# Experts' first product by channel, with W1 stationary in f32 and fetched per tile; the second product split into two f32r parts throughout

### What does this kernel compute?

```python
logits = xf @ gate_w.T                        # xf: 1024 x 256
vals, idx = lax.top_k(logits, 2)
wts = jax.nn.softmax(vals, axis=-1)
h = silu(jnp.einsum('td,efd->tef', xf, w1))   # w1: 8 x 1024 x 256
eo = jnp.einsum('tef,edf->ted', h, w2)        # w2: 8 x 256 x 1024
out = jnp.einsum('ted,te->td', eo, combine)   # combine: the two wts at the chosen experts
```

### What was edited?

The first product has W1 stationary and the transposed tokens moving, in plain f32, so its result is already channel by row and the eight transposes of the inner values are gone. No parts of W1 and of the input are made. W1 is no longer kept in SBUF: the sync engine fetches 1 MB from DRAM for each tile into one of two buffers, once the first product of two tiles before is done. W2 of all eight experts is loaded early, where W1 was, and the late loads during the last sequence are gone; the buffers of the earlier stages that lay over W2 lie over the space of the old W1. The second product takes all eight chunks in f32r parts; the parts of W2 are in two buffers, those of the inner values in one, made from SBUF after the SiLU.

```diff
-        w1s = sb("w1s", [P, NE, KD, FF])
+        spare = sb("spare", [P, NE, KF * D])
...
+        w1 = [spare[:, i, :].rearrange("p (k f) -> p k f", k=KD) for i in range(2)]
...
-        w1_hi = split("w1_hi", [P, 2, KD, FF], "dense")
-        w1_lo = split("w1_lo", [P, 2, KD, FF], "dense", at=2 * KD * FF)
+        w2_parts = split("w2_parts", [P, 2, 2, KF, D], "dense")
...
-        xT_hi = split("xT_hi", [P, 2, KD, P], "h")
-        xT_lo = split("xT_lo", [P, 2, KD, P], "x")
-
-        w2_hi = split("w2_hi", [P, KS, D], "x", at=HALF * D)
-        w2_lo = split("w2_lo", [P, KS, D], "dense", at=free)
-        hsT_hi = split("hsT_hi", [P, KS, P], "xres_h1T")
-        hsT_lo = split("hsT_lo", [P, KS, P], "x", at=(TILES - HALF) * D)
+        xT = h[:].rearrange("p a (k t) -> p a k t", t=P)
+
+        KH = KF // 2
         hs = xhT[:, :]
-        hsT = xres_h1T[:, :].rearrange("p (k t) -> p k t", k=KF)
+        hs_parts = [split("hs_hi", [P, KF * P], "xres_h1T"), split("hs_lo", [P, KF * P], "x", at=HALF * D)]
+
+        def w2_half(q, part, n):
+            return w2_parts[:, q, part, n * KH:(n + 1) * KH, :].rearrange("p f d -> p (f d)")
+
+        def hs_half(part, n):
+            return hs_parts[part][:, n * KH * P:(n + 1) * KH * P]
...
+        pH = [(pG, pY0), pW]
...
-                sp.dma_start(w1s[:, e], d["w1T"][e].rearrange("(k p) f -> p k f", p=P)).then_inc(s["ld_w1"], 16)
-            for e in range(LATE0):
-                sp.dma_start(w2s[:, e], d["w2T"][e].rearrange("(k p) n -> p k n", p=P)).then_inc(s["ld_w2a"], 16)
+                sp.dma_start(w2s[:, e], d["w2T"][e].rearrange("(k p) n -> p k n", p=P)).then_inc(s["ld_w2"], 16)
...
-                if last:
-                    sp.wait_ge(s["y_ps"], NH * BATCH)
-                    for e in (1, 2):
-                        late(e)
-                    sp.wait_ge(s["g_ready"], 2 * BATCH)
-                    for e in (3, 4, 5):
-                        late(e)
-                    sp.wait_ge(s["ssq_ps"], BATCH)
-                    sp.wait_ge(s["o_ps"], BATCH)
-                    late(7)
...
+            def fetch_w1(t, par):
+                if isinstance(t, int) and t < 2:
+                    sp.wait_ge(s["y_ps"], NH * BATCH)
+                else:
+                    sp.wait_ge(s["hid_ps"], 2 * (t - 1))
+                e = expert_of(sp, t)
+                matrix = d["w1T"][bass.ds(e, 1)].rearrange("e (k p) f -> p (e k) f", p=P)
+                if isinstance(t, int) and t == 0:
+                    for columns, landed in ((slice(0, FF // 2), s["w1_first"]), (slice(FF // 2, FF), w1_in[0])):
+                        sp.dma_start(w1[0][:, :, columns], matrix[:, :, columns]).then_inc(landed, 16)
+                else:
+                    sp.dma_start(w1[par], matrix).then_inc(w1_in[par], 16)
+
+            sp.wait_ge(s["tile_ready"], 1)
+            for t in range(MIN_TILES // 8 + 1):
+                fetch_w1(t, t % 2)
+            store_base(LASTB)
+
+            def fetch_body(t, par, m):
+                fetch_w1(t, par)
+            tiles_from_3(sp, fetch_body)
...
-            def round_w1(t, par, first):
-
+            def round_w2(t, par, e, n):
+
+                at = slice(n * KH, (n + 1) * KH)
+                act.copy(w2_half(1 - par, 0, n), w2s[:, bass.ds(e, 1), at, :].rearrange("p e k d -> p (e k d)"))\
+                    .then_inc(s["w2_hi_ready"], 1)
+
+            def hidden(t, par, n, first):
+
+                act.wait_ge(s["hid_ps"], 2 * t + n + 1)
+                if not first:
+                    act.wait_ge(s["hs_ready"], 2 * (t - 1) + n + 1)
+                act.activation(hs[:, n * 512:(n + 1) * 512], pH[par][n][:, :], ACT.Silu).then_inc(s["hid_ready"], 1)
+
+            def round_hs(t, n, first):
+
+                act.wait_ge(s["hid_ready"], 2 * t + n + 1)
+                if not first:
+                    act.wait_ge((s["half_ps"], s["eo_ps"])[n], t)
+                act.copy(hs_half(0, n), hs[:, n * 512:(n + 1) * 512]).then_inc(s["hs_hi_ready"], 1)
+
...
+            def body(t, par, m):
                 e = expert_of(act, t)
-                if not first:
-                    act.wait_ge(s["hid_ps"], 2 * (t - 1))
-                for k in range(KD):
-                    act.copy(w1_hi[:, par:par + 1, k], w1s[:, bass.ds(e, 1), k]).then_inc(s["w1_hi_ready"], 1)
-
-            def x_T(t, par):
-                act.wait_ge(s["xg_T"], t + 1)
-                act.copy(xT_hi[:, par].rearrange("p k t -> p (k t)"), tA[:, 0:KD * P]).then_inc(s["xT_hi_ready"], 1)
-
-            def round_w2(t):
-
-                e = expert_of(act, t)
-                if isinstance(t, int) and t == 0:
-                    act.wait_ge(s["wtab_ps"], 1)
-                else:
-                    act.wait_ge(s["eo_ps"], t)
-                act.copy(w2_hi[:, :, :], w2s[:, bass.ds(e, 1), 0:KS, :].rearrange("p e k d -> p (e k) d"))\
-                    .then_inc(s["w2_hi_ready"], 1)
-
-            def round_hsT(t):
-
-                act.wait_ge(s["hid_T"], 2 * t + 1)
-                if not (isinstance(t, int) and t == 0):
-                    act.wait_ge(s["eo_ps"], t)
-                act.copy(hsT_hi[:].rearrange("p k t -> p (k t)"), pW0[:, :]).then_inc(s["hsT_hi_ready"], 1)
-
-            def hidden(t):
-                for n in range(2):
-                    act.wait_ge(s["hid_ps"], 2 * t + n + 1)
-                    act.activation(hs[:, n * 512:(n + 1) * 512], (pG, pY0)[n][:, :], ACT.Silu)\
-                        .then_inc(s["hid_ready"], 1)
-
-            act.wait_ge(s["tile_ready"], 1)
-            act.wait_ge(s["ld_w1"], 16 * NE)
-            round_w1(0, 0, True)
-            copy_down(LASTB, 1)
-            x_T(0, 0)
-            round_w1(1, 1, True)
-            hidden(0)
-            x_T(1, 1)
-            round_hsT(0)
-            act.wait_ge(s["ld_w2a"], 16 * LATE0)
-            act.wait_ge(s["ld_w2b"], 16 * (NE - LATE0))
-            round_w2(0)
-
-            def body(t, par, m):
-                round_w1(t + 1, 1 - par, False)
-                hidden(t)
-                x_T(t + 1, 1 - par)
-                round_w2(t)
-                round_hsT(t)
+                if not (m is None and t == 1):
+                    act.wait_ge(s["eo_ps"], t - 1)
+                round_w2(t, par, e, 0)
+                round_w2(t, par, e, 1)
+                hidden(t, par, 0, False)
+                hidden(t, par, 1, False)
+                round_hs(t, 0, False)
+                round_hs(t, 1, False)
...
-            def hidden(t, par, first):
+            def hidden(t, par, nth):
 
                 pe.wait_ge(s["xT_ready"], t + 1)
-                pe.wait_ge(s["w1_ready"], KD * (t + 1))
+                if isinstance(t, int) and t == 0:
+                    pe.wait_ge(s["w1_first"], 16)
+                else:
+                    pe.wait_ge(w1_in[par], 16 * nth)
                 for n in range(2):
-                    if not first:
-                        pe.wait_ge(s["hid_ready"], 2 * (t - 1) + n + 1)
-                    triples = []
-                    for k in range(KD):
-                        w_hi, w_lo = [w[:, par, k, n * 512:(n + 1) * 512] for w in (w1_hi, w1_lo)]
-                        x_hi, x_lo = xT_hi[:, par, k, :], xT_lo[:, par, k, :]
-                        triples += [(x_hi, w_hi), (x_hi, w_lo), (x_lo, w_hi)]
-                    product((pG, pY0)[n][:, :], triples).then_inc(s["hid_ps"], 1)
-
-            def hidden_T(t, first):
-                for n in range(2):
-                    pe.wait_ge(s["hid_ready"], 2 * t + n + 1)
-                    if not first:
-                        pe.wait_ge(s["hsT_ready"], 2 * (t - 1) + 2 - n)
-                    for k in range(KF // 2):
-                        f = n * (KF // 2) + k
-                        ins = pe.transpose(pW[n][:, k * P:(k + 1) * P], hs[:, f * P:(f + 1) * P], ident)
-                    ins.then_inc(s["hid_T"], 1)
-
-            def down(t, first):
-                e = expert_of(pe, t)
-                pe.wait_ge(s["hsT_ready"], 2 * t + 1)
+                    if isinstance(t, int) and t == 0 and n == 1:
+                        pe.wait_ge(w1_in[par], 16)
+                    if not (isinstance(t, int) and t < 2):
+                        pe.wait_ge(s["hid_ready"], 2 * (t - 2) + n + 1)
+                    for j in range(KH):
+                        f = n * KH + j
+                        for k in range(KD):
+                            ins = pe.matmul(pH[par][n][:, j * P:(j + 1) * P],
+                                            w1[par][:, k, f * P:(f + 1) * P], xT[:, par, k, :],
+                                            start=(k == 0), stop=(k == KD - 1))
+                    ins.then_inc(s["hid_ps"], 1)
+
+            def down(t, q, first):
+
                 if not first:
                     pe.wait_ge(s["eo_ready"], t)
-                pairs = [(hsT[:, f, :], w2s[:, bass.ds(e, 1), f, :]) for f in range(KS, KF)]
-                for n, (l, r) in enumerate(pairs):
```

(161 more changed lines are left out.)

### What did one profiled run look like?

How to read it: one execution, slowest core, us unless ns; L and a number is a source line. 1 busy time by engine, 2 the same in 40 slices (tenths; PEclk the granted TensorE clock), 3 DMA queues, 4 the chain that set the end, 5 groups by cost and what they waited for, 6 DMA issues and landing times.

```text
span 343.2 us, 6323 instructions
## 1 busy us (share of the span) xinstructions
PE 303.7 (88%) x1684; PEld 256.4 (75%) x1685; DVE 249.4 (73%) x500; ACT 181.4 (53%) x303; POOL 132.3 (39%) x194
## 2 busy tenths in 40 slices
PE   1998999999999899969527999999999999999970
PEld 1887688786887688747324878988899888988860
DVE  3288968387666968297797688888887888788860
ACT  1765643834726633801205775577756776577710
POOL 5440244304541244301117224656454454545431
PEclk9999999989999999989955899999999999999997
DMA  7935997510231005102994112321322222221311
GB/s 245 364 122 163 413 411 254 198 47 0 80 105 62 0 1 184 41 20 82 349 335 132 54 46 33 47 46 31 43 33 36 40 33 43 39 37 31 45 31 15
DMA packets 22652, 36.82 MB, mean 107 GB/s; under 512 B 1760, under 2 KB 17680, under 8 KB 22640
## 3 DMA queue, kind: packets, MB, share of 16 engines
q1 hardware_dynamic: 18656, 31.05, 26.1%
q0 software_dynamic: 3984, 5.64, 9.9%
HBM read 31.64 MB, written 5.04 MB: 107 GB/s over the span
## 4 chain that ended last, share of the span: by engine, by line
PE 66%; DVE 11%; DMA 6%; ACT 6%; issue 5%; SPq 2%; POOL 1%; DVEq 1%; ACTq 0%; POOLq 0%
PE bank L781 29%; PE bank L1056 9%; PE bank L1065 8%; PE bank L883 6%; PE bank L1046 4%; PE bank L899 3%; DMA x<-in_x 3%; DMA xf_s<-xf 2%; PE bank L936 2%; DVE w2s L1246 2%; DVE w2s L1155 2%; PE bank L1022 1%; ACT w2s L653 1%; DVE w2s L1261 1%; SPq L303 1%
## 5 line engine op out<-in xcount | busy, mean ns | idle before, releaser
L781 PE MATMUL bank<-xhT,dense 128*128 128x256 f32 x272 | 62.5, 387 | 0.0
L781 PEld LDWEIGHTS bank<-xhT,dense 128*128 128x128 f32 x272 | 52.3, 195 | 7.6
L1421 DVE TENSOR_TENSOR w_lo<-w1s,w_hi 128x1024 fp32r<-128x1024 f32 x42 | 49.6, 1220 | 4.8 <-ACT w_hi L724 3.8
L724 ACT CAST w_hi<-w1s 128x1024 fp32r x42 | 42.0, 1048 | 10.5 <-DVE tile_ei L1404 9.3
L737 ACT CAST w_hi<-w2s 128x1024 fp32r x20 | 20.9, 1047 | 43.1 <-PE bank L1065 43.0
L543 POOL DMA_INDIRECT out<-xf,idx_out x19 | 31.1, 1635 | 31.8 <-DVE xf L1482 28.5
L1056 PE MATMUL bank<-w2s,xres_h1T 128*128 x160 | 38.0, 380 | 0.9 <-DVE xres_h1T L1436 0.9
L883 PE MATMUL bank<-dense,w2s 128*128 128x256 f32 x128 | 36.3, 423 | 0.0
L781 PE MATMUL bank<-w_hi,xT_hi 128*128 128x512 f32 x80 | 34.3, 428 | 1.7 <-DVE xT_lo L1412 1.6
L525 POOL DMA_INDIRECT xn<-xf_s,idx_in x23 | 26.2, 1138 | 19.3 <-POOL idx_in L522 13.0
L781 PE MATMUL bank<-w_hi,xT_lo 128*128 128x512 f32 x80 | 32.2, 403 | 0.0
(11 more groups left out here) (204 smaller groups left out, 586.6 us busy)
## 6 DMA issues: line engine op xcount, KB each, us to landing
w1s<-in_w1T SPq DMA_DIRECT2D x8, 1024.0 KB, 15.9
w2s<-in_w2T SPq DMA_DIRECT2D x8, 1024.0 KB, 11.0
dense<-da_s SPq DMA_DIRECT2D x8, 512.0 KB, 4.2
w2s<-q_s SPq DMA_DIRECT2D x4, 512.0 KB, 3.9
dense<-in_in_projT SPq DMA_DIRECT2D x1, 1160.0 KB, 6.7
dense<-in_up SPq DMA_DIRECT2D x1, 1024.0 KB, 8.9
dense<-in_down SPq DMA_DIRECT2D x1, 1024.0 KB, 11.5
xf_s<-xf SPq DMA_DIRECT2D x4, 256.0 KB, 2.2
```

The source lines that it names most:

```text
L724: act.copy(w1_hi[:, par:par + 1, k], w1s[:, bass.ds(e, 1), k]).then_inc(s["w1_hi_ready"], 1)
L781: ins = pe.matmul(out_, l, r, start=(n == 0), stop=(n == len(pairs) - 1))
L1421: ve.tensor_tensor(w1_lo[:, par:par + 1, k], w1s[:, bass.ds(e, 1), k], w1_hi[:, par:par + 1, k].bitcast(F32), ALU.subtract).then_inc(s["w1 ...
```

### How long did it take before?

| | |
|---|---|
| time, median of 3 runs (lowest to highest) | 342.91 us (342.67 to 344.88) |
| the profiled execution: its time, its span | 345.43 us, 343.2 us |
| TensorE busy | 303.7 us, 88% of the span |
| VectorE, ScalarE, GpSimd busy | 249.4, 181.4, 132.3 us |
| chain of waits, share of TensorE, of DMA | 66%, 6% |
| VectorE low part of 128x1024 of a weight, each | 1.22 us |
| ScalarE high part of the same, each | 1.05 us |
| DMA traffic | 36.82 MB, mean 107 GB/s |

### What was predicted before the run?

The prediction took TensorE to bound the tile stage. From 342.9 us it took off 9.7 (8.2 over 17 steady tiles, 2 less 0.5 at the start), giving 333.2 us, with 328.5 to 340 in 8 of 10 cases.

### Did it help?

Slower: a run takes 0.68% more time than it did.

The changed kernel takes 346.83 us, the median of 16 runs (344.94 to 348.38); the kernel before takes 344.60 us in 16 runs (342.67 to 346.13). The ratio is 1.0068, with a 95% interval of 1.0046 to 1.0089: slower by 0.7%, where 333.2 us were forecast. The forecast was counted from 342.91 us, the median of the three runs known then. The two profiled executions lie closer together than the medians (345.76 us with a span of 343.5, and 345.43 us with 343.2), so the traces account for a difference of 0.3 us and not for all of the 2.2.

A forecast was written before the change was run, and what follows sets the result against it.

The forecast's parts named there:

- the start of the tile stage: Before the steady tiles: W1's low-part wait (1.22 us) and first transposes go, 2 us gained, less 0.5 for W1's first fetch.
- TensorE bounds the tile stage, and a tile takes 6.54 us instead of 7.02: Tile stage: TensorE needs 3.46 + 0.22 + 2.86 us a tile, 0.48 less, 8.2 us over 17 steady tiles.
- W1 lands within 9.6 us of its issue, as one fetch runs at a time: Tile stage fetches: W1 must land within 9.6 us; such a copy took 11.0 when several shared the queue.
- The strongest way to the other side: Tile stage: fetches take 11.0 us, sharing DMA engines with gathers and scatters; a tile takes 7.2, total about 345 us.

### Why was the prediction wrong?

The prediction was 333.2 us, 9.7 below the three runs of the kernel before that were known (342.9); the change made the kernel 0.7% slower (346.83 beside 344.60 us, 16 runs each). The step that failed is the start of the tile stage, put at a gain of 1.5 us, where each fetch was taken to be issued as soon as its buffer is free. The main cause is the place of one fetch in the sync engine's program. With that fetch issued ahead of the store (and tile 4's, for which TensorE never waited, right behind it, ahead of the loop) the kernel took 340.86 us, 1.0% faster than before the change (0.9898, interval 0.9853 to 0.9943), so the order costs 5.9 us by the times and 5.2 by the traces.

Point by point:

- **TensorE bounds the tile stage, and a tile takes 6.54 us instead of 7.02.** The mechanism was right, the size too large: 6.66 us. The 32 f32 instructions take 3.57 us, 0.112 each, where 3.46 was taken from half of a 256-column one; the transpose and the second product take 3.09, as forecast (3.08). The gain is 0.36 us a tile over 15 turns, 5.4 us, not 0.48 over 17, 8.2 us.
- **The start gains 2 us, less 0.5 for the first fetch.** This is the step that failed. It gained nothing even with the order mended (tile 4 at 216.57 us, 216.47 before the change) and lost 5.3 us as the kernel was. The sum counted what left the path (the low part of W1, 1.22 us) and put one number on what came. New on the path were the late fetch and the first gather beside 2 MB of W1 (5.75 us, 3.28 before). The low part of W1 only made room for that of W2, which VectorE makes ahead of tile 2's input, as long as the other: TensorE waits 1.50 us there, where it waited 0.66. And tile 0's product got longer, 32 f32 instructions (3.57 us at full clock) for 12 f32r ones (2.77). Before the change too it ran mostly at half clock (granted 0.50 from 187 to 191 us).
- **W1 lands within 9.6 us of its issue, as one fetch runs at a time.** The median fetch landed 5.0 us after its issue. But the argument starts at the issue, and took for granted that the issue comes when the buffer is free. The diff shows the store between the fetches of tiles 2 and 3; the prediction didn't ask what that store waits for.
- **The strongest way to the other side: each fetch takes 11 us because gathers and scatters share the DMA engines, about 345 us.** The time came out near that for another reason. With W1's fetches cut to 32 of 1024 columns from tile 3 on, a tile still took 6.66 us, and the time fell by 0.3%, within the intervals. The traffic does delay the scatters, from 1.0 to between 4.0 and 4.6 us behind their rows, and that costs 0.7 us once, at the end (the last one 2.32 us behind its rows, 1.65 with the fetches cut).

The start from the chain of waits, first before the change, then after (start, length):

```profile
182.31 3.28 DMA xn<-xf_s,idx_in
...
187.31 5.17 PE bank L781 x12
```

```profile
180.69 5.75 DMA xn<-xf_s,idx_in
...
187.75 6.48 PE bank L1035 x32
```

One event to count from sorts gain from loss, as executions of kernels alike up to there issue this gather anywhere between 180.43 and 182.09 us. From its issue to the end of tile 0's product it was 10.2 us before the change, and 11.7 to 13.5 in the four executions traced with the late fetch put right. From there to tile 4's product it was 24.0 us before, and 22.4 to 22.6 in the four. So the start does gain 1.4 to 1.6 us, behind the end of tile 0's product, and loses 1.5 to 3.3 ahead of it.

The terms add up to what the traces show: -9.7 forecast, +5.2 for the order (tile 4 at 221.81 against 216.57), +2.8 in the tile stage, +1.6 for the rest of the start, +0.5 from tile 19's start to the last scatter make +0.4 us, and the spans differ by +0.3. The 1.6 are the least certain: they come from single executions, and the same product of tile 0 took between 5.22 and 6.76 us in kernels alike up to there.

On waits like the sync engine's the Trainium skill says, in "DMA: Bandwidth & Descriptors", section "Anatomy of one DMA — SWDGE (gpsimd) path", that DMA engines don't wait on semaphores; the wait is held by the issuing sequencer before it dispatches. The trace agrees: everything behind the store's wait was issued after it, the fetch at 208.24 us, and at 199.31 us once it stood in front. The Trainium skill's "TensorE: Matmul & The Clock Gate", section "HAM oscillation — how this bites in real kernels", describes a kernel whose waits for a DMA throttle TensorE, so that the next products start cold. The trace agrees at the wait for W1: the granted clock is 0.58 in the 2.6 us behind it and 1.00 ahead of it.

```profile
207.10:210.20 3.10, 3.10 (x28) 3.02 (x26) 3.10 (x4) 1.22 (x2) 1.77 (x3) 1.00 0.44 112
210.20:213.40 3.20, 0.13 (x2) 0.00 (x0) 1.60 (x4) 2.10 (x3) 2.20 (x2) 1.00 0.98 360
213.42:216.00 2.58, 2.58 (x13) 2.58 (x14) 2.05 (x2) 0.49 (x1) 0.00 (x0) 0.58 1.02 387
216.00:218.70 2.70, 2.70 (x21) 2.70 (x20) 0.00 (x0) 0.60 (x1) 0.41 (x2) 0.77 0.26 43
```

These are stretches of the changed kernel (TensorE busy is the second number, the clock third from the end). In the second one TensorE stands still and the fetch is under way at 360 GB/s.

What stays open: the rest of the start. Taking 0.8 us from the first gather, by holding back tile 1's fetch, and taking away the 1.50 us wait at tile 2 each left the time where it was (341.00 and 340.60 us beside 340.86), but with intervals that reach 0.45 to 0.6% to either side the times can't rule out a gain of 1 to 1.5 us. For the wait the trace decides: it comes back as 0.76 and 0.26 us ahead of tile 3, behind VectorE's last dense result, and 0.3 us are gained. For the gather nothing decides. Holding back tile 1's fetch explains 0.8 of the 2.4 us by which the gather got longer; whether tile 0's own fetch makes the rest was not tested.

### What carries over to other kernels?

When a load moves from "once, early" to "per tile, just in time", read the issuing engine's program in order and ask of each fetch what the instruction in front of it waits for; a time to landing that fits says nothing of the time of issue. A steady gain per tile is easily read from a few rows, but the few tiles before the steady part have their own chain, and a number for them needs its own rows. Where two engines share that chain, a wait removed on one can come back a tile later: of 1.50 us taken away here, 1.02 came back. And compare such a start from an event inside it, as executions of kernels that are alike up to there reached it up to 1.7 us apart.

### What was not expected of the hardware?

Behind a wait of 3.09 us on TensorE the granted clock was 0.58, the 1.2 GHz level for most of the next 2.6 us, and that cost 1.7 us on top of the wait; a wait of 1.50 us at 203.41 us had no such effect (the product behind it took 3.84 us). How long TensorE stays at half clock can change from one execution to the next: the same 32 instructions of tile 0 took 6.76 us in one, with the clock at 0.50 until 193 us, and 5.22 us in another, with 0.59 from 189 to 190 us and 1.00 from there on. That is 1.5 us of the 2.5 by which these two differ, though their kernels differ only from tile 3 on. Scatters with add beside 197 GB/s of other traffic took 4.5 to 5.3 us to land in the middle of the changed kernel; as each waits for the one before it, they fell 4.0 to 4.6 us behind their rows and stayed there, and TensorE did not wait for them. In the chain of waits they are then 24% of the span, and with the traffic cut the time fell by 0.3%, within the intervals: the chain names what ended last, not what the time would follow.
